# Last layer's queries and keys: rotation moved from the tokens' side into an exchanged weight and a turned table

## The edit

Queries and keys of the last layer are projected with channels on partitions already: the weight is the stationary operand and `hT` the moving one. Two projections are made, one with the weight and one with a copy of it whose channel pairs are exchanged (`wqk3[:, 1]`); the first is multiplied by the cosine and the second by the signed sine, and the two products are added. The tables therefore have to lie with channels on partitions as well: ScalarE widens them (`wide3`), TensorE turns them (8 transposes) and ScalarE copies them out (`tab3`), all inside the state-space layer, where ScalarE also makes the arranged and exchanged weights and biases (6 copies). The bias of the queries still enters by matmuls; that of the keys is turned to a column (`kb3`) and added by VectorE in the instruction that multiplies. The masked queries are made by ScalarE in four instructions, the values of both batches go to one bank after the keys, and GpSimd's sum of the residual and the output bias waits for the keys.

```diff
         window[1] = 0
-        qk3, ra3, rb3 = (carve(window, [P, S3, P]) for n in range(3))
         p3 = carve(window, [P, NP3, NT, P])
+        wide3 = carve(window, [P, 2, NT, P])
...
+        tab3 = carve(early, [P, G, 2, TG])
+        wqk3, bqk3 = (carve(early, [P, 2, 2, P]) for n in range(2))
+        qab3, kab3 = carve(early, [P, 2, P]), carve(early, [P, G, 2, TG])
+        q3, kb3 = carve(early, [P, P]), carve(early, [P, 2])
...
-        Q3_BANK, K3_BANK = 5, (2, 3)
+        Q3_BANK, K3_BANK, V3_BANK, TABLE_BANK, BIAS3_BANK = 2, ((6, 3), (0, 1)), 7, (0, 4), 5
...
+            eng.wait_ge(sem("wide3"), 2)
+            for b in range(G):
+                claim(eng, TABLE_BANK[b], "tab3", b + 1)
+                for j in range(2):
+                    for wt in range(NB):
+                        last = pe.transpose(bank(TABLE_BANK[b])[:, tile_cols(j * NB + wt)], wide3[:, j, b * NB + wt, :], ident)
+                last.then_inc(sem("tab3_mm"), 1)
             eng.wait_ge(sem("cg"), 2)
             for b in range(G):
                 claim(eng, 6 + b, "xr", G * 2 + b + 1)
                 for wt in range(NB):
                     mm(bank(6 + b)[:, tile_cols(wt)], hT[:, tile_cols(b * NB + wt)], dg[:, :], wt == 0, False)
             modulations_of_time()
-            keep_warm(0, 6)
+            eng.wait_ge(sem("qk3_w"), 6)
+            claim(eng, BIAS3_BANK, "kb3", 1)
+            for v in range(2):
+                last = mm(bank(BIAS3_BANK)[:, v:v + 1], bqk3[:, v, 1, :], row0[:, 0:1])
+            last.then_inc(sem("kb3_mm"), 1)
+            keep_warm(2, 5)
...
-            def l3_qkT(b):
-                def turn(o, j):
-                    return pe.transpose(o, qk3[:, j, :], ident)
-
-                eng.wait_ge(sem("rope3"), b + 1)
-                if b == 0:
-                    claim(eng, Q3_BANK, "qm3", 1)
-                    turn(bank(Q3_BANK)[:, 0:P], 0).then_inc(sem("qT3_mm"), 1)
-                claim(eng, K3_BANK[b], "kT3", b + 1)
-                for wt in range(NB):
-                    last = turn(bank(K3_BANK[b])[:, tile_cols(wt)], 1 + b * NB + wt)
-                last.then_inc(sem("kT3_mm"), 1)
-
-            eng.wait_ge(sem("ld_w3"), 16)
-            qk_biases(3, 0)
+            def l3_query_biases():
+
+                claim(eng, Q3_BANK, "rope_t3", 1)
+                for v in range(2):
+                    mm(bank(Q3_BANK)[:, tile_cols(v)], bqk3[:, v, 0, :], row0[:, :], v == 0, False)
+
+            def l3_queries():
+
+                eng.wait_ge(sem("hT"), G * 4 + 1)
+                for v in range(2):
+                    last = mm(bank(Q3_BANK)[:, tile_cols(v)], wqk3[:, v, 0, :], hT[:, 0:P], False, v == 1)
+                last.then_inc(sem("q3_mm"), 1)
+
+            def l3_all_keys(b):
+
+                eng.wait_ge(sem("hT"), G * 4 + b + 1)
+                for v in range(2):
+                    claim(eng, K3_BANK[b][v], "rope_t3", 2 + 2 * b + v)
+                    mm(bank(K3_BANK[b][v])[:, 0:TG], wqk3[:, v, 1, :], hT[:, half(b)]).then_inc(sem("k3_mm"), 1)
+
+            eng.wait_ge(sem("qk3_w"), 6)
+            l3_query_biases()
             norm_turn(4, 0)
-            keep_warm(3, 4)
-            queries_and_keys(3, 0)
+            keep_warm(5, 3)
+            l3_queries()
+            norm_turn(4, 1)
+            l3_all_keys(0)
+            l3_all_keys(1)
             values(3, 0)
-            norm_turn(4, 1)
-            qk_biases(3, 1)
-            queries_and_keys(3, 1)
-            l3_qkT(0)
             values(3, 1)
-            keep_warm(6, 3)
-            l3_qkT(1)
-            keep_warm(0, 2)
+            keep_warm(5, 2)
...
+            norm_evac(2, 0)
+            eng.wait_ge(sem("ld_w3"), 16)
+            for j, name in enumerate(("cos3", "sin3")):
+                act.copy(wide3[:, j, :, :].rearrange("p w (g d e) -> p w g d e", g=G3, e=G3),
+                         W(name)[:, D3:].rearrange("p (w d) -> p w d", d=D3).unsqueeze(2).unsqueeze(4).to_broadcast([P, NT, G3, D3, G3]))                   .then_inc(sem("wide3"), 1)
+            norm_evac(2, 1)
+
+            for o, i in ((wqk3, W("wqkv3")[:, 0:2 * P]), (bqk3, W("rqkv3"))):
+                act.copy(o[:, 0, :, :].rearrange("p j (g r) -> p j g r", g=G3), i.rearrange("p (j r g) -> p j g r", j=2, g=G3))\
+                   .then_inc(sem("qk3_w"), 1)
+                for n in range(2):
+                    act.copy(o[:, 1, :, :].rearrange("p j (g d n e) -> p n j g d e", g=G3, n=2, e=G3)[:, n],
+                             i.rearrange("p (j d n e g) -> p n j g d e", j=2, n=2, e=G3, g=G3)[:, 1 - n]).then_inc(sem("qk3_w"), 1)
             for b in range(G):
-                norm_evac(2, b)
+                eng.wait_ge(sem("tab3_mm"), b + 1)
+                act.copy(tab3[:, b, :, :].rearrange("p j q -> p (j q)"), bank(TABLE_BANK[b])).then_inc(sem("tab3"), 1)
+            eng.wait_ge(sem("kb3_mm"), 1)
+            act.copy(kb3[:, :], bank(BIAS3_BANK)[:, 0:2]).then_inc(sem("kb3"), 1)
...
 
             norm_evac(4, 0)
             eng.wait_ge(sem("ones_v"), 4)
             norm_evac(4, 1)
+            eng.wait_ge(sem("q3"), 1)
+            eng.wait_ge(sem("lane3"), 1)
+            for e in range(G3):
+                act.activation(qm3[:, e, :], q3[:, :], ACT.Copy, scale=lane3[:, e:e + 1]).then_inc(sem("qm3"), 1)
             values_evac(3, 0)
-            for b in range(G):
-                eng.wait_ge(sem("kT3_mm"), b + 1)
-                act.copy(kT3[:, half(b)], bank(K3_BANK[b])[:, 0:TG]).then_inc(sem("kT3"), 1)
             values_evac(3, 1)
...
             norm_pow(4)
             eng.wait_ge(sem("xr"), G * 3 + 1)
             eng.wait_ge(sem("xn"), NT * 5)
+            eng.wait_ge(sem("kT3"), G)
             tt(Xb[:, 0, :], X[:, 0, :], W("rao"), ALU.add).then_inc(sem("xb"), 1)
...
-            def l3_rope_parts(b):
-                s = slots3(b)
-                n = (s.stop - s.start) * D3
-                eng.wait_ge(sem("ld_w3"), 16)
-                eng.wait_ge(sem("qk_mm"), G + b + 1)
-                v = bank(QK_BANK[b])[:, 0:n * H3].rearrange("p (r h) -> p r h", h=H3)
-                r1, r2 = (x[:, s, :].rearrange("p w (r h) -> p (w r) h", h=H3) for x in (ra3, rb3))
-                cos, sin = (W(x)[:, s.start * D3:s.stop * D3] for x in ("cos3", "sin3"))
-                tt(r1, v, cos.unsqueeze(2).to_broadcast([P, n, H3]), ALU.mult).then_inc(sem("rope_t3"), 1)
-                for e in range(2):
-                    tt(r2[:, e:n:2, :], v[:, 1 - e:n:2, :], sin[:, e:n:2].unsqueeze(2).to_broadcast([P, n // 2, H3]),
-                       ALU.mult).then_inc(sem("rope_t3"), 1)
-
-            def l3_rope(b):
-                s = slots3(b)
-                eng.wait_ge(sem("rope_t3"), 3 * (b + 1))
-                a, b2 = (x[:, s, :].rearrange("p w (r g) -> p w g r", g=G3) for x in (ra3, rb3))
-                tt(qk3[:, s, :].rearrange("p w (g r) -> p w g r", g=G3), a, b2, ALU.add).then_inc(sem("rope3"), 1)
-
             def l3_queries():
-                eng.wait_ge(sem("qT3_mm"), 1)
-                eng.wait_ge(sem("lane3"), 1)
-                tt(qm3[:, :, :], bank(Q3_BANK)[:, 0:P].unsqueeze(1).to_broadcast([P, G3, P]),
-                   lane3[:, :].unsqueeze(2).to_broadcast([P, G3, P]), ALU.mult).then_inc(sem("qm3"), 1)
+
+                eng.wait_ge(sem("tab3"), 1)
+                eng.wait_ge(sem("q3_mm"), 1)
+                tt(qab3[:, :, :], bank(Q3_BANK)[:, 0:2 * P].rearrange("p (v q) -> p v q", v=2), tab3[:, 0, :, 0:P], ALU.mult)\
+                    .then_inc(sem("rope_t3"), 1)
+                eng.wait_ge(sem("rope_t3"), 1)
+                tt(q3[:, :], qab3[:, 0, :], qab3[:, 1, :], ALU.add).then_inc(sem("q3"), 1)
+
+            def l3_all_keys(b):
+
+                eng.wait_ge(sem("tab3"), b + 1)
+                eng.wait_ge(sem("kb3"), 1)
+                for v in range(2):
+                    eng.wait_ge(sem("k3_mm"), 2 * b + v + 1)
+                    stt(kab3[:, b, v, :], bank(K3_BANK[b][v])[:, 0:TG], kb3[:, v:v + 1], tab3[:, b, v, :], ALU.add, ALU.mult)\
+                        .then_inc(sem("rope_t3"), 1)
+                eng.wait_ge(sem("rope_t3"), 5 if b else 3)
+                tt(kT3[:, half(b)], kab3[:, b, 0, :], kab3[:, b, 1, :], ALU.add).then_inc(sem("kT3"), 1)
 
             residual_norm(3, ("down_mm", G), 6, False)
-            l3_rope_parts(0)
-            l3_rope(0)
-            l3_rope_parts(1)
-            l3_rope(1)
             l3_queries()
+            l3_all_keys(0)
+            l3_all_keys(1)
...
```

More of the change, by code:

```diff
@@ L210, in build_program, with qk_pieces @@
         QK_BANK, V_BANK = (6, 0), (7, 1)
[L212 to L219, removed]
+        def qk_pieces(b):
+            return [(b * NB + wt, slice(wt * 2 * P, (wt + 1) * 2 * P), slice(0, 2 * P)) for wt in range(NB)]
         def turned1(w, j):
@@ L243, in btiles @@
             return slice(b * NB, (b + 1) * NB)
-        def slots3(b):
-            return slice(0, 1 + NB) if b == 0 else slice(1 + NB, S3)
         def lane(h):
```

(34 more changed lines are left out.)

## What the kernel has to compute

```python
def _rope(x):                      # T tokens, 8 channels a head
    ...
    x0, x1 = (x[..., 0::2], x[..., 1::2])
    o0 = x0 * cos - x1 * sin
    o1 = x1 * cos + x0 * sin
    return jnp.stack([o0, o1], axis=-1).reshape(x.shape)

def _mha(x, w_qkv, b_qkv, w_ao, b_ao, n_head):
    qkv = x @ w_qkv + b_qkv
    q, k, v = jnp.split(qkv, 3, axis=-1)
    q = _rope(q.reshape(B, T, n_head, hd)).transpose(0, 2, 1, 3)
    k = _rope(k.reshape(B, T, n_head, hd)).transpose(0, 2, 1, 3)
    ...
    attn = jnp.einsum('bhqd,bhkd->bhqk', q, k) * (1.0 / np.sqrt(hd))
    attn = jax.nn.softmax(attn, axis=-1)
    out = jnp.einsum('bhqk,bhkd->bhqd', attn, v)
    ...
h = _rmsnorm(x, g1) * (1.0 + scale1[:, None, :]) + shift1[:, None, :]
x = x + _mha(h, w_qkv, b_qkv, w_ao, b_ao, n_head)
```

## Baseline

| | |
|---|---|
| time, median of 3 runs | 131.45 us (131.32 to 131.86) |
| the profiled execution's own time | 131.09 us |
| its span, slowest of 8 cores | 129.3 us (128.2 to 129.3) |
| PE, PEld, DVE, ACT, POOL busy | 92%, 66%, 69%, 47%, 31% |
| TensorE clock granted, by core | 0.998 to 1.0 |
| chain that ended last | PE 77%, DVE 13%, issue 3%, ACT 3%, POOL 1% |

### One profiled run, no edit

How to read it: one execution, slowest core, us unless ns; L and a number is a source line. 1 busy time by engine, 2 the same in 40 slices (tenths; PEclk the granted TensorE clock), 3 DMA queues, 4 the chain that set the end, 5 groups by cost and what they waited for, 6 DMA issues and landing times.

```text
span 129.3 us, 2726 instructions; the slowest of 8 cores (128.2 to 129.3 us)
## 1 busy us (share of the span) xinstructions
PE 119.3 (92%) x1008; PEld 85.1 (66%) x1008; DVE 89.4 (69%) x249; ACT 60.8 (47%) x126; POOL 39.4 (31%) x77
## 2 busy tenths in 40 slices
PE   6999999998989799999998998899899999987892
PEld 2148889997656356658895575489674577764381
DVE  0368799987988999955988699643595968414322
ACT  4227224654885768656741200282136047486150
POOL 1052456942025799504703101340300111100110
PEclk9999999999999999999999999999999999999999
DMA  3999999800000000000000000000000000000000
GB/s 81 235 226 341 310 257 351 322 27 0 0 8 0 0 0 0 0 5 0 3 0 0 8 0 0 0 0 0 0 5 0 0 5 0 5 0 5 0 0 20
DMA packets 2536, 7.15 MB, mean 55 GB/s; under 512 B 236, under 2 KB 1500, under 8 KB 2268
## 3 DMA queue, kind: packets, MB, share of 16 engines
q1 hardware_dynamic: 2380, 6.72, 17.2%
q10 hardware_dynamic: 144, 0.27, 0.8%
HBM read 6.92 MB, written 0.07 MB: 54 GB/s over the span
## 4 chain that ended last, share of the span: by engine, by line
PE 77%; DVE 13%; issue 3%; ACT 3%; POOL 1%; POOLq 0%; DVEq 0%
PE pp L307 65%; DVE window L1199 3%; DVE early L1199 3%; PE pp L590 3%; PE pp L386 2%; PE pp L481 2%; DVE early L1574 1%; DVE xn L1205 1%; POOL rstd L1041 1%; ACT early L931 1%; PE pp L610 1%; PE pp L527 1%; DVE squares L1432 1%; PE pp L690 1%; DVE X L1208 1%
## 5 line engine op out<-in xcount | busy, mean ns | idle before, releaser
L307 PE MATMUL pp<-zeros 128*128 128x512 bf16 (+1 forms) x88 | 22.8, 404 | 1.5 <-POOL zeros L1043 1.0
L1041 POOL TENSOR_TENSOR rstd<-var,mhalf 128x2 f32<-128x2 f32 (+1 forms) x11 | 7.7, 703 | 46.1 <-DVE var L1205 46.1
L854 ACT ACTIVATE hT<-pp,shf,scl 128x256 f32<-128x256 f32 (+1 forms) x11 | 6.1, 553 | 22.9 <-PE pp L481 22.9
L307 PEld LDWEIGHTS pp<-zeros 128*128 128x128 bf16 (+1 forms) x88 | 8.2, 102 | 8.5 <-issue 2.8
L1636 DVE TENSOR_REDUCE nm<-pp 128x1 f32<-128x512 f32 x16 | 10.1, 684 | 3.0 <-PE pp L307 3.0
L307 PE MATMUL pp<-hT,w_sb 128*128 128x256 f32 (+1 forms) x48 | 10.7, 355 | 0.1
L1019 ACT ACTIVATE window<-pp 128x512 f32<-128x512 f32 x16 | 8.5, 598 | 4.7 <-PE pp L307 4.7
L920 ACT ACTIVATE gT<-pp,w_sb 128x256 f32<-128x256 f32 x16 | 7.2, 474 | 4.1 <-PE pp L307 4.1
L307 PE MATMUL pp<-kT,early 32*128 32x128 f32 (+1 forms) x80 | 8.9, 355 | 0.1
L307 PEld LDWEIGHTS pp<-hT,w_sb 128*128 128x128 f32 x48 | 7.3, 190 | 1.7 <-ACT hT L854 1.1
L307 PE MATMUL pp<-early,qT 128*128 128x512 f32 x16 | 7.7, 602 | 0.7 <-ACT early L931 0.7
(11 more groups left out here) (230 smaller groups left out, 260.6 us busy)
## 6 DMA issues: line engine op xcount, KB each, us to landing
wm_sb<-wm SPq DMA_DIRECT2D x1, 1290.0 KB, 10.0
w_sb<-w SPq DMA_DIRECT2D x1, 1078.5 KB, 18.1
rw_sb<-rows SPq DMA_DIRECT2D x1, 832.0 KB, 13.2
w_sb<-w SPq DMA_DIRECT2D x1, 790.5 KB, 14.4
early<-adj SPq DMA_DIRECT2D x2, 384.0 KB
w_sb<-w SPq DMA_DIRECT2D x1, 706.0 KB, 19.1
w_sb<-w SPq DMA_DIRECT2D x1, 311.0 KB, 5.0
xT<-xt ACTq DMA_DIRECT2D x1, 266.0 KB, 4.0
```

Of the source, the lines that this page charges most:

```text
L307: return pe.matmul(o, l, r, start=start, stop=stop)
L854: return act.activation(o, i, ACT.Identity, bias=bias, scale=scale)
L1041: return pool.tensor_tensor(o, a, b, op)
```

## Measured

Run time went down by 0.65%.

| | before | after |
|---|---|---|
| median of 20 runs each, us | 131.46 | 130.93 |
| ratio, 95% interval | | 0.9935 (0.9908 to 0.9962) |
| span of the profiled execution, core 0 | 129.3 | 127.5 |
| PE, DVE, ACT, POOL busy on the page (slowest core: 0 before, 7 after), us | 119.3, 89.4, 60.8, 39.4 | 119.8, 88.5, 65.9, 38.3 |

The change is faster: 0.65%, by the interval between 0.4% and 0.9%, which of 131.46 us is 0.85 (0.5 to 1.2) us. The medians are of all 20 executions and the ratio of the fast ones alone, so it is not their quotient.

A forecast was written before the change was run, and what follows sets the result against it. The prediction took a cross-engine chain from the last norm to the first scores as the bound, not engine throughput. A 1.3 us gain less 0.1 to 0.2 us in the state-space layer gave 1.15 us less: 130.3 us, between 129.6 and 131.0.

The forecast's parts named there:

- The net: Whole kernel: 1.15 us less, giving 130.3 us.
- The direction: Whole kernel: faster by over 0.5% at chance 0.80, within 0.5% at 0.15, slower at 0.05.
- the place of the gain: Last layer, between the last norm's second batch and the first scores: transposes, copies and strided additions leave the chain.
- the place of the price: State-space layer: table copies on ScalarE and eight transposes ahead of TensorE's zero matmuls.
- The gain: Start of the last layer: scores start near 97.0 us instead of 98.32, 1.3 us earlier.
- 0.7 us for the queries: VectorE after the last norm: one multiplication of 0.42 us and a short addition of about 0.28, to 94.2 us.
- 2.7 for both batches of keys: VectorE, last layer: per batch two fused operations of about 0.45 us and an addition of 0.42, 1.35 with hand-offs.
- The masked queries: ScalarE, last layer: four short operations after 94.6 us, ready about 95.7, off the path.
- The rival: Last layer, from a follow-up run, not the prediction: TensorE's order gives a good part of 1.06 us; no chance given.
- The price: State-space layer: zeros end at 78.5 us, states' projection starts up to 0.4 us late, 0.1 to 0.2 on the path.
- The two copies that widen the tables: ScalarE, state-space layer: 0.6 us each, inside 1.5 us of idling before the norm's second batch, which is hardly delayed.
- The way in which the kernel would have been slower: State-space layer: copies at twice the plain row delay norm batch and projection over 1 us each, 132.3 us; slower: 0.05.

## Looking back

### Why the prediction was nearly right, and where two terms were mis-sized

**The main cause.** The kernel is faster since the transposes and ScalarE's copies that lay between VectorE's last addition and the first scores of the last layer are gone. From the moment VectorE begins to apply the last norm to the second batch, 4.30 us pass to the first scores instead of 5.37, on every core. Of these 1.06 us, 0.90 lie between that addition and the scores (1.00 us before, 0.10 after); VectorE's own series of operations ends only 0.16 us sooner (4.20 us after it began on the norm, 4.36 before). In the state-space layer 0.37 us are given back, where the added matmuls hold up TensorE. The net is 0.69 us by the traces, and 0.85 (0.5 to 1.2) by the times, whose ratio is 0.9935 (0.9908 to 0.9962).

**The direction, the place of the gain and the place of the price** came as predicted, and the median of 130.93 us lies in the range of 129.6 to 131.0, at its upper end. The net did not: 1.15 us was predicted for it and 0.69 measured by the traces, since the gain was put too high and the price too low. With other loaded data in place of the prepared tables, weights and column, the new way alone kept the gain (4.23 us to the scores) and paid no price (4.93 us from the first scan of the state-space layer to its first residual sum, as before the change). The preparation alone, put into the old kernel, paid the price and gained nothing (5.30 and 5.37 us; ratio 1.0032, 1.002 to 1.0045). They are two separate terms.

**The gain was predicted at 1.3 us and measured 1.06.** The prediction added up VectorE's operations one behind the other, 0.7 us for the queries and 2.7 for both batches of keys, with the scores 0.1 us behind. The failed step is that sum, as if nothing else could hold VectorE up: it waited 0.27 us for the first projected keys, since TensorE makes them behind the second batch's transposes, which wait for the norm. Two smaller misses cancel, which is luck: the queries were done 0.87 us after the norm was applied, some 0.1 us later than predicted, and the 2.7 us for the keys measured 2.58 (93.92 to 96.50), of which an addition of 0.42 us measured 0.424. The masked queries, put on ScalarE, were ready 1.34 us ahead of the last keys, off the path as predicted. The Trainium skill (VectorE: DVE Perf Modes, "The TRN2 errata — SBUF-src ops pay a fixed extra latency per instruction") gives an fp32 add of two tensors as (N+151)/0.96 ns, an estimate of 424 ns for 256 elements, and the trace agrees.

The one other order that was run did not win that wait back. With the first batch's keys projected ahead of those transposes the stretch grew from 4.30 to 4.67 us: the two projections hold TensorE for about 0.87 us, the transposes came 1.19 instead of 0.63 us after the norm began, and VectorE waited 0.52 us for the second batch in place of 0.27 for the first. The last 0.12 us came from TensorE: two matmuls on zeros stand ahead of the scores, and both in this kernel and in the one with the keys' bias by matmul the scores started 0.52 us after these began, 0.22 and 0.18 us behind VectorE's last addition. In the changed kernel they started 0.70 us after. An estimate from this is that TensorE's list leaves only 0.18 us to be gained there by a faster VectorE, as long as the two zeros stay; a run without them was not made.

**The rival, that TensorE's order and not the shorter series makes the gain,** holds for a small part. The old kernel with the second batch's transposes and projections ahead of the first batch's values took 5.22 us in place of 5.37, so at most 0.15 of 1.06 us. Its VectorE ended 4.21 us after it began on the norm, as in the changed kernel (4.20), and the scores were still 1.02 us away: what the order cannot give is the 0.90 us of transposes and copies.

**The price was predicted at 0.1 to 0.2 us and measured 0.37.** The prediction was that eight transposes for the tables, 0.9 us less one matmul on zeros saved, push TensorE's zeros past the moment when the rotated states are ready, so that their projection starts up to 0.4 us late, of which 0.1 to 0.2 reach the path. (By these terms the zeros end at 78.4 us and not at the 78.5 it names; that changes nothing.) The mechanism was right: with two matmuls on zeros instead of five in this place the stretch was back at 4.93 us and the kernel at 130.20 against 131.27 us (ratio 0.991, 0.9887 to 0.9934), with the granted clock at 0.998 to 1.0. The mis-sized term is what was added to TensorE: the transposes took 0.87 us, but the two one-column matmuls for the keys' bias were left out of the sum, and they took 0.37. The trace of before had the price for them, four one-column matmuls in 0.81 us. The projection of the rotated states began 0.65 us after they were ready, where it had begun 0.06 us after, 0.59 us later. Of that, VectorE hid 0.23 us: it has the second batch's states and two small operations to do before it reads the result, and waits for TensorE only then (0.28 us, where it had not waited). So some 0.37 us reached the path. Without the two column matmuls, and with the transposes and all five zeros in place, the projection began 0.20 us late and the stretch was 4.93 us: what the prediction did count would have cost nothing.

**ScalarE's copies do not show.** The two copies that widen the tables took 1.12 us together (1.2 predicted) and ended 0.48 us before ScalarE was wanted for the next batch. The way in which the kernel would have been slower, these copies at twice the plain price, did not come about. The rearranging copies of the weights were slow, 0.65 us for 256 elements where a plain copy from PSUM takes 0.37, but they ended at 74.90 us, over 1 us before TensorE wanted them at 76.07.

**One part of the change works against the rest.** With the keys' bias entered by matmuls at the last layer, in place of zeros and idle time, and no column, both stretches shrank, to 4.93 and 4.12 us, and the kernel took 130.22 against 131.46 us (ratio 0.9917, 0.9897 to 0.9936). By the traces that is 0.55 us less than the changed kernel; by the times alone the intervals of the two ratios overlap. The column cost 0.37 us of TensorE's list in the state-space layer, and on VectorE, where the series at the last layer is critical, adding and multiplying in one instruction took 478 ns against 422 for multiplying alone. Its removal and the three zeros fewer were not run together; both give back the same 0.37 us.

### What to carry to other kernels

To shorten a series across engines, make the product come out in the layout in which it is used, and turn the constants instead of the data; the turning of constants then has to be put where its engine has slack. Matmuls on zeros look like slack and aren't: whatever is put ahead of them has to be taken off their number, counted in the trace's time and with every small matmul in the sum, while the granted clock is watched. When the critical engine's list gets shorter, look at the next one: here 0.25 us saved on VectorE gave 0.18, since two matmuls on zeros stood ahead of the scores. A bias is free on the engine that idles or multiplies zeros at that moment, and has a price on the one whose list is the critical one, even when it is fused into an instruction that is there already.

### What was not expected of the hardware

- The fused add-and-multiply with a column operand (128x256, fp32, from PSUM) took 478 ns, the plain multiplication of the same shape 422; two in a row took 0.88 against 0.79 us.
- Two fp32 matmuls of a single column took 0.37 us of TensorE's time (76.07 to 76.44 us in the weight loads of core 0), nearly as much as one fp32 matmul of 256 columns (about 0.43 us, half of the 0.87 for two).
- The stretches from the first norm of the state-space layer to the first scores of the last one repeat within 0.02 us across the eight cores of each kernel (the one from there to the end spreads by 0.1 to 0.4 us), while the time to reach them varied by 3 us (68.2 to 71.2) in one execution: differences of 0.1 us can be read from one trace by stretches, and not from its span.
